# Full-height operands and another order of a tile's steps in a graph layer with product-key experts

## The edit

Operands that had 3 or 50 rows get 128, with zeros in the rows that the products newly read where the other side isn't zero; three fills on GpSimd are added for them. Two VectorE operations per head take 49 columns in place of 50. Each similarity group is issued in two calls (products with the high part of x, then with its low part), in the same order within a group. The lists of PE, ACT and POOL get another order, as shown; four chunks of the next aggregate go ahead of group 3.

```diff
-        cbias = sb("cbias", [3, D], BF16)
-        up_rows = sb("up_rows", [3, P], BF16)
+        cbias = sb("cbias", [P, D], BF16)
+        up_rows = sb("up_rows", [P, P], BF16)
-        up_sb = sb("up_sb", [S, D])
+        up_sb = sb("up_sb", [P, D])
-        tiny = sb("tiny", [3, 1], BF16)
+        tiny = sb("tiny", [P, 1], BF16)
-        wt = sb("wt", [S, P])
+        wt = sb("wt", [P, P])
...
+            pool.memset(cbias[:], 0.0).then_inc(filled, 1)
+            pool.memset(up_sb[:], 0.0).then_inc(filled, 1)
+            pool.memset(wt[:], 0.0).then_inc(filled, 1)
...
# POOL, one step
+                if live(-1) and live(0):
+                    sum_top(i - 1)
                 if live(2):
                     residual(i + 2, b)
                     mean_of(i + 2)
                 if live(-1) and live(0):
-                    sum_top(i - 1)
                     weigh(i - 1)
...
                     sum_heads(i - 1)
-                    scale_by_gelu(i - 1, 1 - b)
                 if live(2):
                     low_of_x2t(i + 2)
+                if live(-1) and live(0):
+                    scale_by_gelu(i - 1, 1 - b)
+                if live(-2):
+                    finish(i - 2, b)
                 if live(0):
                     fall(i, b)
-                if live(-2):
-                    finish(i - 2, b)
...
# ACT, one step
-                if live(1):
-                    keep_sim(i + 1, 1 - b, 0)
                 if live(2) and not (i == -1):
                     mean(i + 2, b)
                 if live(1):
+                    keep_sim(i + 1, 1 - b, 0)
                     keep_sim(i + 1, 1 - b, 1)
+                if live(-2):
+                    keep_wt(i - 2)
                 if live(2):
                     keep_lhs(i + 2)
                 if live(-1):
                     exp_top(i - 1)
                     exp(i - 1)
-                if live(-2):
-                    keep_wt(i - 2)
+                if b and live(0):
+                    gelu_two(i - 1)
+                if live(-1):
+                    mark(i - 1)
+                if live(2):
+                    relu(i + 2)
+                if live(4):
+                    mask_inv(i + 4, b, 0)
                 if live(1):
                     keep_sim(i + 1, 1 - b, 2)
-                if b and live(0):
-                    gelu_two(i - 1)
-                if live(2):
-                    relu(i + 2)
-                if live(-1):
-                    mark(i - 1)
-                if live(4):
-                    mask_inv(i + 4, b, 0)
-                    mask_inv(i + 4, b, 1)
                 if live(2):
                     squares_of(i + 2)
                 if live(1):
+                    keep_h(i + 1, 1 - b)
+                if live(4):
+                    mask_inv(i + 4, b, 1)
+                if live(1):
                     keep_sim(i + 1, 1 - b, 3)
-                if live(1):
-                    keep_h(i + 1, 1 - b)
...
# DVE, take()
-                    n[h] = signal(dve.max(best[:, h, 8:16], rem1[:, h]), sb_)
+                    n[h] = signal(dve.max(best[:, h, 8:16], rem1[:, h, 1:S]), sb_)
...
-                    last = dve.match_replace(rem2[:, h], best[:, h, 8:16], rem1[:, h], TAKEN)
+                    last = dve.match_replace(rem2[:, h, 1:S], best[:, h, 8:16], rem1[:, h, 1:S], TAKEN)
...
# PE, the step after the last tile, and one step
                     turn_w(i - 2)
+                    keep_warm(1)
                     ascend(i - 2)
-                    keep_warm(1)
...
                 if live(1):
-                    similar(i + 1, (0,))
+                    similar(i + 1, (0,), (0,))
+                    similar(i + 1, (0,), (1,))
+                    similar(i + 1, (1,), (0,))
+                    similar(i + 1, (1,), (1,))
                 if live(-2):
                     turn_w(i - 2)
-                if live(1):
-                    similar(i + 1, (1,))
                 if live(2):
                     turn(i + 2, b)
                 if live(1):
-                    similar(i + 1, (2,))
+                    descend(i + 1)
+                    similar(i + 1, (2,), (0,))
+                    similar(i + 1, (2,), (1,))
                 if live(2):
                     combine(i + 2)
+                if live(3):
+                    aggregate(i + 3, 1 - b, 0, 4)
+                if live(1):
+                    similar(i + 1, (3,), (0,))
+                    similar(i + 1, (3,), (1,))
                 if live(-2):
                     ascend(i - 2)
-                if live(1):
-                    similar(i + 1, (3,))
-                    descend(i + 1)
                 if live(3):
-                    aggregate(i + 3, 1 - b, 0, 18)
+                    aggregate(i + 3, 1 - b, 4, 18)
```

More of the change, by code:

```diff
@@ L282, in spread_bias @@
                 sp.wait_ge(cpart_step, 5)
-                sp.dma_start(cbias[:], cpart[:]).then_inc(bias_in, 16)
+                sp.dma_start(cbias[0:3], cpart[:]).then_inc(bias_in, 16)
             def load_raw(t, b):
@@ L332, in _ @@
             load_quarter(1)
-            sp.wait_ge(filled, 8)
+            sp.wait_ge(filled, 11)
             load_cur(0, 0)
@@ L339, in _ @@
             sp.dma_start(down_sb[:], down_t.rearrange("(c p) s -> p c s", p=P)).then_inc(expert_in, 16)
-            sp.dma_start(up_sb[:], up).then_inc(expert_in, 16)
+            sp.dma_start(up_sb[0:S], up).then_inc(expert_in, 16)
             load_raw(2, 0)
@@ L359, in _ @@
             pool.memset(ones[:], 1.0).then_inc(filled, 1)
-            pool.wait_ge(filled, 8)
+            pool.wait_ge(filled, 11)
             pool.affine_select(out=ident[:], in_=ident[:], compare_op=ALU.not_equal, fill=1.0, base=0,
@@ L718, in keep_wt @@
                 act.wait_ge(wt_done, t + 1)
-                act.copy(wt[:], wt_ps if t < T - 1 else last_wt_ps).then_inc(wt_ready, 1)
+                if t == 0:
+                    act.wait_ge(filled, 11)
+                act.copy(wt[0:S], wt_ps if t < T - 1 else last_wt_ps).then_inc(wt_ready, 1)
             def step(i, b, live):
@@ L824, in _ @@
             dve.memset(minus_one[:], -1.0).then_inc(zeroed, 1)
+            dve.memset(rem2[:, :, 0:1], TAKEN).then_inc(zeroed, 1)
             def mask_first(part):
@@ L1132, in fold_bias @@
             def fold_bias():
-                pe.wait_ge(filled, 8)
+                pe.wait_ge(filled, 11)
                 pe.matmul(up_ps[0:1, 0:D], ones_row[:, 0:1], bc_in, start=True, stop=False)
@@ L1252, in turn_x2, with similar @@
                 mm.then_inc(tp2_done, 1)
-            def similar(t, gs=range(4)):
+            def similar(t, gs=range(4), parts=(0, 1)):
                 for g in gs:
[L1257 to L1267, removed]
+                    bank = sim_ps[g % 2][:].rearrange("p a k -> p (a k)")
+                    cols = slice(g * 512, (g + 1) * 512)
+                    if 0 in parts:
+                        if t == 0 and g > 0:
+                            pe.wait_ge(lo_split, 2 * g + 2)
+                        at_least(pe, sim_ready, 4 * t + g - 1)
+                        if g == 0:
+                            pe.wait_ge(x2hi_ready, t + 1)
+                        for k in range(KD):
+                            for rhs in (wsim_hi, wsim_lo):
+                                if t == 0 and g == 0:
+                                    pe.wait_ge(hi_split if rhs is wsim_hi else lo_split, k + 1)
+                                pe.matmul(bank, x2t_hi[:, k], rhs[:, k, cols], start=(k == 0 and rhs is wsim_hi),
+                                          stop=False)
+                    if 1 in parts:
+                        if g == 0:
                             pe.wait_ge(x2lo_ready, t + 1)
-                        mm = pe.matmul(sim_ps[g % 2][:].rearrange("p a k -> p (a k)"), lhs[:, k],
-                                       rhs[:, k, g * 512:(g + 1) * 512], start=(n == 0), stop=(n == len(products) - 1))
-                    mm.then_inc(sim_done, 1)
+                        for k in range(KD):
+                            mm = pe.matmul(bank, x2t_lo[:, k], wsim_hi[:, k, cols], start=False, stop=(k == KD - 1))
+                        mm.then_inc(sim_done, 1)
             def descend(t):
```

## The program it belongs to

```
n = layernorm(x)                                   # x: 3327 x 256
mask = (adj > 0)                                   # adj: 3327 x 3327
agg = mask @ n / max(deg, 1)
x = x + relu(concat(n @ W_self + b, agg @ W_nb + b) @ W_comb + b)
q = layernorm(x) @ W_q                             # 2 x 8 heads x 128
sim = q . keys                                     # 16 rows of 128 keys per node
sx, sy = top16(sim[0]), top16(sim[1])
scores, idx = top16(sx[i] + sy[j])                 # over 16 x 16 sums
h = softmax(scores) * gelu(x . down[idx])
x = x + sum(h * up[idx])
```

## The kernel as it stood

| | |
|---|---|
| median of 3 runs | 448.88 us |
| profiled execution, its own time | 449.3 us |
| span of its profile | 447.5 us |
| busy PE / DVE / ACT / POOL | 415.6 / 429.7 / 350.7 / 343.2 us |
| chain that ended last: DVE / PE | 83% / 8% of the span |
| L946, DVE replace over 42 columns, x200 | mean 194 ns |
| L956, DVE replace over 50 columns, x200 | mean 201 ns |
| DVE idle between 110 and 400 us | no wait listed |

### One profiled run, no edit

How to read it: one execution, slowest core, us unless ns; L and a number is a source line. 1 busy time by engine, 2 the same in 40 slices (tenths; PEclk the granted TensorE clock), 3 DMA queues, 4 the chain that set the end, 5 groups by cost and what they waited for, 6 DMA issues and landing times.

```text
span 447.5 us, 11190 instructions
## 1 busy us (share of the span) xinstructions
PE 415.6 (93%) x2719; PEld 293.6 (66%) x2719; DVE 429.7 (96%) x3067; ACT 350.7 (78%) x635; POOL 343.2 (77%) x849
## 2 busy tenths in 40 slices
PE   1699999999999999999999999999999999997726
PEld 1579577766776677667766776677667766774214
DVE  5698989999999999999999999999999999999995
ACT  3856548898889888988898889888988898856551
POOL 4647175788888888889888978898889788977864
PEclk9999999999999999999999999999999999999868
DMA  8993724354235424542454235423542360000001
GB/s 279 382 421 110 310 67 154 135 178 159 68 153 190 161 68 152 189 158 73 150 190 168 67 144 189 161 74 146 190 169 65 145 214 26 25 1 12 13 12 37
DMA packets 21072, 62.70 MB, mean 140 GB/s; under 512 B 2395, under 2 KB 16526, under 8 KB 17806
## 3 DMA queue, kind: packets, MB, share of 16 engines
q1 hardware_dynamic: 21006, 61.98, 39.7%
HBM read 55.42 MB, written 3.41 MB: 131 GB/s over the span
## 4 chain that ended last, share of the span: by engine, by line
DVE 83%; PE 8%; issue 2%; SPq 2%; DMA 2%; ACT 1%; POOL 1%; POOLq 0%; ACTq 0%; DVEq 0%
DVE rest L919 23%; DVE s L914 18%; DVE s L924 16%; DVE rem L956 8%; DVE rem L946 8%; DVE top L951 5%; DVE top L937 3%; DMA raw<-in_adj_t 2%; PE sim_ps L1269 2%; PE sim_ps L1148 1%; PE agg_ps L1219 1%; PE agg_ps L1218 1%; PE agg_ps L1159 1%; PE agg_ps L1169 1%; SPq L256 1%
## 5 line engine op out<-in xcount | busy, mean ns | idle before, releaser
L1219 PE MATMUL agg_ps<-hi,mask 128*128 128x257 f16 x650 | 146.7, 273 | 0.0
L1218 PE MATMUL agg_ps<-lo,mask 128*128 128x256 f16 x625 | 140.1, 273 | 0.0
L919 DVE MATCH_REPLACE8 rest<-s,sim_sb 128x128 f32<-128x128 f32 x416 | 110.6, 282 | 0.0
L914 DVE MAX8 s<-sim_sb 128x8 f32<-128x128 f32 x416 | 90.1, 283 | 1.1 <-ACT sim_sb L679 1.1
L924 DVE MAX8 s<-rest 128x8 f32<-128x128 f32 x416 | 90.4, 284 | 0.0
L679 ACT ACTIVATE sim_sb<-sim_ps,wsim_scale 128x512 f32<-128x512 f32 x104 | 71.1, 683 | 22.1 <-PE sim_ps L1269 22.1
L1269 PE MATMUL sim_ps<-wsim_hi,x2t_hi 128*128 128x512 f16 x208 | 79.7, 383 | 1.2 <-ACT sim_sb L606 0.7
L1269 PE MATMUL sim_ps<-wsim_lo,x2t_hi 128*128 128x512 f16 x208 | 79.3, 381 | 0.0
L1219 PEld LDWEIGHTS agg_ps<-hi,mask 128*128 128x128 f16 x650 | 65.1, 100 | 7.5
L1218 PEld LDWEIGHTS agg_ps<-lo,mask 128*128 128x128 f16 x625 | 61.2, 98 | 7.0
L1269 PE MATMUL sim_ps<-wsim_hi,x2t_lo 128*128 128x512 f16 x208 | 62.3, 381 | 0.0
(11 more groups left out here) (167 smaller groups left out, 872.8 us busy)
## 6 DMA issues: line engine op xcount, KB each, us to landing
raw<-in_adj_t SPq DMA_DIRECT2D x25, 1664.0 KB, 7.2
x_cur<-in_x SPq DMA_DIRECT2D x25, 128.0 KB, 6.9
out_x<-out_sb SPq DMA_DIRECT2D x25, 128.0 KB, 6.3
xs_cur<-xs SPq DMA_DIRECT2D x24, 128.0 KB, 7.1
xs<-in_x SPq DMA_DIRECT2D x3, 768.0 KB, 7.4
x<-in_wq_t SPq DMA_DIRECT2D x4, 512.0 KB, 12.8
raw<-in_adj_t SPq DMA_DIRECT2D x2, 832.0 KB, 9.0
x<-in_keys_t SPq DMA_DIRECT2D x4, 256.0 KB, 13.6
```

Of the source, the lines that this page charges most:

```text
L914: done = [signal(dve.max(best[k][:, 0:8], sim_sb[:, b, q]), sb_) for k, q in enumerate(rows)]
L919: done[k] = signal(dve.match_replace(rest[:, k], best[k][:, 0:8], sim_sb[:, b, q], TAKEN), sb_)
L1218: pe.matmul(agg_ps[b][:, 0:D], mask[:, b, c], lo[:, c], start=False, stop=False)
L1219: mm = pe.matmul(agg_ps[b][:, 0:D + 1], mask[:, b, c], hi[:, c, 0:D + 1], start=(c == 0), stop=(c == T - 1))
```

## A guess before measuring

The prediction took two almost level engines to bound the loop, TensorE at 14.90 us a tile and VectorE at 14.82. Gains of 0.65, 0.4, 0.3 and 0.2 us summed to 1.5 us: 447.4 us expected, between 446.2 and 449.0.

## Measured

The kernel needs nearly the same time, 0.41% less.

The changed kernel takes 447.28 us (median of 6 runs, 447.00 to 447.69); the kernel before, run beside it, 449.07 us (median of 6). The ratio is 0.9959 (95% interval 0.9948 to 0.9970): 1.8 us faster, between 1.3 and 2.3.

The account below looks back on a forecast made before the run.

Parts of the forecast that it names:

- The pace: Loop: VectorE, at 14.82 us a tile, uses up its slack by about 310 us; from about 344 us TensorE, at 14.90, sets the pace.
- The loop's gain from TensorE: Late loop: full-height operands give back only what TensorE held up, 8 x 0.08 = 0.65 us.
- What the gaps cost TensorE: Few-row products: gaps that nothing releases cost 0.54 us a tile; closing most leaves TensorE needing about 14.4 us.
- The columns: VectorE in the loop: narrower columns save about 1 ns each, 16 a tile over 25 tiles, 0.4 us.
- The start: Ahead of the loop: TensorE is on the chain from 47 to 62 us, with one bias gap in it, 0.3 us.
- The three fills: GpSimd at the start: the fills fall in its wait for the first statistics.
- The end: After the loop: one warming product leaves the path of the last turn of w, 0.2 us.
- The other order: Loop: the new order can win nothing more, as VectorE doesn't wait.
- a round on ScalarE's list: ScalarE's reordered copies may close a longer loop: 15.0 us a tile, about 4 us more, 452 us; slower by over 0.2%: 0.15.

## Review

### Why the prediction was right, and which of its steps missed

The main cause: before, TensorE needed 14.90 us a tile and VectorE 14.82, and the 0.08 us between them, paid in some eight tiles from about 315 us on, was TensorE's idle time around products of 3 and 50 rows. Full-height operands took that away, and VectorE, which does not wait any more, sets the pace alone. With the full-height operands as the only change the loop lost 0.65 us and the kernel took 448.05 against 449.49 us (ratio 0.9964, nearly the whole change's 0.9959); with the new order as the only change it became 0.18% slower, with the narrower columns as the only change it stayed as it was. Of the 1.73 us that the profiles show behind the first turn of the aggregate, the full heights gave 1.02, the columns on top of them 0.54, and the new order a net 0.17, by a gain at the end. The timed runs are too coarse to tell the last two parts from nothing.

Point by point:

- The pace. The prediction took TensorE as the engine that sets the pace late in the loop and VectorE as the bound behind it. Both hold: a quicker VectorE alone changed nothing (ratio 0.9997), while closing the gap around one single product, the addend to the degree, gave 0.60 us of loop, as TensorE fell to 14.71 us a tile and thus just below VectorE.
- The loop's gain from TensorE: 0.65 us forecast, 0.65 us measured with the heights alone.
- What the gaps cost TensorE. The prediction took 0.54 us a tile from the weight loads' idle time before the bias and the addend, and so 14.4 us of need. The sum came out near by luck, as its working missed in two ways that cancel. The two idle times overstate what these two places cost: the addend alone cost 0.19 us (14.90 against 14.71 us a tile), against 0.21 of idle time, and the bias about 0.2, against 0.33. And a third place was overlooked, the 50-row step up, with another 0.2 us. From the first product of the combination over the bias and the step up to the next group, first before, then with the heights alone in a tile without a wait:

```profile
93.74 1.89 PE L1244 MATMUL ob_bank<-wab,lhs 128*128 128x256 f32 x8
95.77 0.70 PE L1289 MATMUL up_ps<-up_sb,wt 50*128 50x256 f32 x2
96.40 0.39 PE L1269 MATMUL sim_ps<-wsim_hi,x2t_hi 128*128 128x512 f16 x1
```

```profile
107.72 1.89 PE L1249 MATMUL ob_bank<-wab,lhs 128*128 128x256 f32 x8
109.56 0.60 PE L1294 MATMUL up_ps<-up_sb,wt 128*128 128x256 f32 x2
109.99 0.38 PE L1274 MATMUL sim_ps<-wsim_hi,x2t_hi 128*128 128x512 f16 x1
```

  That is 2.66 us and 2.27: 0.19 less up to the step up and 0.20 less from there. With the addend's 0.19 the price was 0.58 us, and the need, estimated from these numbers, 14.3 us; no tile ran at it, as the fastest, of 14.49 us, holds a wait of the step up for ScalarE. The third place stood in the waits of the kernel before as two lines, ten tiles each, and one of them carries ScalarE's name:

```profile
PEld sim_ps L1269 <- issue: 3.3, 10, 0.3
PEld sim_ps L1269 <- ACT sim_sb L679: 3.3, 10, 0.3
```

  Neither error mattered for the time, because VectorE caps the gain.
- The columns: 0.4 us forecast, 0.54 measured on top of the heights, but not by the forecast's count. The narrower columns took 0.012 us a tile off VectorE's pace (14.819 to 14.807 us), 0.3 us over the loop, and not 0.016. The other 0.2 us or so goes with a single stop of VectorE in an early tile (0.21 us of idle time), which the profile puts down to no other engine and which the kernels with 49 columns don't have there.
- The start: 0.3 us forecast for the bias's gap on the chain from 47 to 62 us, 0.21 measured. The bias and the group behind it in the chain, first before, then after:

```profile
53.95 0.21 PE ob_bank L1245
54.16 1.40 PE sim_ps L1269 x6
```

```profile
53.37 0.11 PE ob_bank L1253
53.48 0.86 PE sim_ps L1277 x4
54.34 0.43 PE sim_ps L1283 x2
```

  The bias's own step lost 0.10 us and the six products behind it 0.11 (1.40 against 0.86 + 0.43). The forecast took the idle time of 0.33 us for the cost, and that was again more than the time that it cost. The three fills cost the start nothing, as said: GpSimd's wait for the first statistics shrank from 3.69 us to 3.04 with the heights alone, and its next step began at 6.19 us against 6.20.
- The end: 0.2 us forecast, for a warming product that leaves the way to the last turn of w; 0.40 measured. The chain between the last two tiles, before, then with the heights alone, then with the whole change:

```profile
442.92 0.42 PE agg_ps L1294 x2
```

```profile
442.02 0.22 PE agg_ps L1299 x2
```

```profile
440.33 0.70 PE up_ps L1302 x2
441.03 0.12 PE sim_ps L1298
```

  The warming product and what led up to it stood at 0.42 us. Half of it was the change-over from 50 rows, closed by the heights; moving the product took the other 0.22, so that the turn of w follows the step up directly. The forecast counted the product alone and left the change-over out.
- The other order. The prediction said that it could win nothing more in the loop, and feared a round on ScalarE's list of 15.0 us. The first holds: full-height operands and narrower columns in the old order have the same loop, 368.07 us, as the whole change, 368.14 us. The second did not come: ScalarE waits 1.2 us a tile for VectorE's count. But the order is not neutral: without the heights it costs 1.7 us in the loop (15.01 us a tile), as it sets the bias and the step up apart and TensorE then idles in four places instead of three. The prediction did not see that order and heights hang together.

The Trainium skill's page "TensorE: Matmul & The Clock Gate", in its section "Why this matters for your kernels", says that a single product over 32 rows takes the same time as one over 128. The trace agrees: the bias itself took 0.28 us with 3 rows and 0.27 us with 128, so the added rows cost nothing. The Trainium skill's page "TensorEngine Tiling (Array Packing)", section "Key Properties", says that changing the tiling mode drains TensorE. The price at the borders of the few-row products has that shape, but no run here tells this cause from another.

### What to carry to other kernels

Compare the periods of two busy engines over many tiles (14.82 and 14.90 us here), not their busy shares, and see how the slack between them shrinks. A gain on the slower engine is worth only the distance to the next one, and a saving on the faster one is worth nothing until then. Products with few rows among full-height ones cost TensorE at both borders (about 0.1 us each at the bias here): give their operands zeros up to the full height, and do that before the order is changed, as an order that scatters them pays more.

### What the runs showed of the hardware

A product of 3 rows and a single column costs TensorE 0.19 us in its place among full-height products (14.90 against 14.71 us a tile); with 128 rows that cost was gone. Setting two few-row products apart, by the new order alone, raised the idle time of TensorE's weight loads from about 0.87 to 1.3 us a tile and the tile from 14.90 to 15.01 us. A weight load's idle time was more than the time that it cost: 0.33 us of it at the bias went with 0.21 us on the chain. VectorE's pace changed by about 0.01 us a tile with one column less in 16 instructions.
